# A scan layer with a routed expert layer: answer rows read from tags in the scattered rows, half of the final sums on TensorE, increments regrouped by DMA

### Which function is being tuned?

```python
# layer 1: a state-space scan, 32 heads of 8 columns, 64 states, chunks of 32 tokens
x = x + ssd(layernorm(x))
    dA = dt * A                                   # per token and head
    L = exp(segsum(dA))                           # decays inside a chunk
    Y = einsum(C, B, L, x*dt) + C @ carried_state * exp(cumsum(dA)) + D*x
    ... Y @ out_w.T + out_b
# layer 2: 16 experts of width 176, 4 per token, and a shared expert of width 704
x = x + moe(layernorm(x))
    probs = softmax(x @ gate_w.T); topk_w, topk_idx = top_k(probs, 4)
    topk_w = topk_w / topk_w.sum()
    out = shared(x) * sigmoid(x @ gate_vec.T) + sum_j topk_w[j] * expert[topk_idx[j]](x)
```

### Which lines change?

- Each row of the normalised copy in DRAM gets two tag columns before it and two behind it, which hold four row numbers of `y_dram`, one for each of the token's four choices. Choice j is scattered as a span of the row (`SPANS`) that starts or ends so that the slot's largest tag is the answer row of that choice. VectorE reads the tags of each gathered tile with a maximum and takes the maximum with a row of its own for empty slots. The one-hot matrices, their bursts and their copies are left out.
- The regrouping of the increments goes through DRAM: a store of `da`, then four loads in another order. The ScalarE copies are left out.
- The final sums of the even tiles go to TensorE, as matmuls with diagonal matrices of the weights, which ScalarE makes; VectorE adds their result. The loads of the answers are grouped differently in their semaphores.

```diff
+XW = D + 4
+SPANS = ((0, D + 2), (1, D + 2), (2, D + 3), (2, D + 4))
+PLACE = (1, 0, 2, 3)
+LOADS = [(q, q + 1) for q in range(4)] + [(q, q + 2) for q in range(4, NT, 2)]
+DUMP = XT * P
...
+        "tags": np.stack([DUMP + s * T + np.arange(NT)[None, :] * P + r[:, None] for s in (1, 0, 2, 3)], 2).reshape(P, 4 * NT),
+        "starts": np.broadcast_to(np.tile([a for a, _ in SPANS], NT), (P, NT * TOPK)),
+        "dumps": np.arange(XTP)[None, :] * P + r[:, None],
...
+        da_d = nc.dram_tensor("da_dram", (PAIRS, P, 2, H), F32, kind="Internal").ap()
...
             sp.dma_start(rcst[:, :], rcst_in).then_inc(rconsts_in, 16)
+            sp.wait_ge(rconsts_in, 16)
+            for a, i in ((0, 0), (2 + D, 2)):
+                sp.dma_start(xn2_d.rearrange("(q p) d -> p q d", p=P)[:, :, a:a + 2],
+                             rconst("tags").rearrange("p (q t) -> p q t", t=4)[:, :, i:i + 2]).then_inc(tags_stored, 16)
             sp.wait_ge(rows_zeroed, 1)
...
                 if u < PAIRS:
+                    sp.wait_ge(da_made, u + 1)
+                    sp.dma_start(da_d[u], da[:, u % 2]).then_inc(da_stored[u % 2], 16)
+                    sp.wait_ge(da_stored[u % 2], 16 * (u // 2 + 1))
+                    if u >= 2:
+                        sp.wait_ge(daq_lo_made, u - 1)
+                    for a in range(HQ):
+                        src = da_d[u].rearrange("(c l) b (a g) -> a l b c g", c=C, a=HQ)
+                        sp.dma_start(daq[L * a:L * a + L, u % 2], src[a]).then_inc(daq_in[u % 2], 16)
                     sp.wait_ge(xdt_made, u + 1)
...
-                pool.wait_ge(daq_made, C * HQ * (u + 1))
+                pool.wait_ge(daq_in[u % 2], 16 * HQ * (u // 2 + 1))
...
-            def by_quarter(u):
-                act.wait_ge(da_made, u + 1)
-                if u >= 2:
-                    act.wait_ge(daq_lo_made, u - 1)
-                for a in range(HQ):
-                    for c in range(C):
-                        nc.scalar.copy(daq[L * a:L * a + L, u % 2, :, c, :],
-                                       da[L * c:L * c + L, u % 2, :, a * HG:(a + 1) * HG]).then_inc(daq_made, 1)
...
-                    pool.indirect_dma_start(out=xs_d, out_offset=bass.IndirectOffsetOnAxis(ap=slot_i[:, i:i + 1], axis=0),
-                                            in_=xg[:, 2 + q % 2, :], in_offset=None).then_inc(x_scattered[q % 2], 16)
+                    a, b = SPANS[j]
+                    pool.indirect_dma_start(out=xs_d.rearrange("r (w o) -> (r w) o", o=1),
+                                            out_offset=bass.IndirectOffsetOnAxis(ap=slot_i[:, i:i + 1], axis=0),
+                                            in_=xg[:, 2 + q % 2, a:b], in_offset=None).then_inc(x_scattered[q % 2], 16)
...
-            def one_hots(h):
-            ...
-            def y_rows():
...
-            def slot_rows(n):
-                pe.wait_ge(hot_made, 2 * (n + 1))
-                pe.wait_ge(s_added, 2 * n + 2)
-                for i in range(PB):
-                    last = nc.tensor.matmul(bank[7][:, 0:XTP], hot_p[:, n % 2, i, :], hot_t[:, n % 2, i, :],
-                                            start=(i == 0), stop=(i == PB - 1))
-                last.then_inc(slot_rows_made, 1)
-                pe.wait_ge(slot_rows_copied, n + 1)
...
+            def read_tags(k, slot):
+
+                tags = xg[:, slot, :].rearrange("p (a b) -> p a b", b=2)[:, 0:D // 2 + 2:D // 2 + 1, :]
+                nc.vector.tensor_reduce(column(tag_f, k), tags, AX.XY, ALU.max).then_inc(tags_read, 1)
+
+            def y_rows(k):
+                dve.wait_ge(tags_read, k + 1)
+                nc.vector.tensor_tensor(column(y_row, k), column(tag_f, k), column(rconst("dumps"), k), ALU.max).then_inc(y_rows_made, 1)
...
             def e_step(k, n, j):
                 e_gated(k, j % 2)
                 if not isinstance(k, int) or k + 2 < XT:
                     e_xlow(k + 2, j % 2)
+                    read_tags(k + 2, (j + 2) % XG)
                 e_tlow(k - 1, (j - 1) % 2)
+                if not isinstance(k, int) or k + 2 < XT:
+                    y_rows(k + 2)
...
+            act.wait_ge(e_down_made, XT)
+            for n in range(NT // 2):
+                for j in range(TOPK):
+                    i = nc.scalar.activation(diag[:, n, j, :], const("ident"), ACT.Identity, scale=wgt[:, 2 * n, j:j + 1])
+                i.then_inc(diags_made, 1)
...
-            for q in range(NT + 1):
-                for j in range(TOPK // 2):
-                    if q >= 1:
-                        join(q - 1, TOPK // 2 + j)
-                    if q < NT:
-                        join(q, j)
+            for n in range(NT // 2):
+                join(2 * n + 1, 0)
+                join(2 * n + 1, 1)
+                dve.wait_ge(pe_summed, n + 1)
+                nc.vector.tensor_tensor(res[:, 2 * n, :], bank[1 + n % 4][:, 0:D], res[:, 2 * n, :], ALU.add).then_inc(pe_sum_added, 1)
+                join(2 * n + 1, 2)
+                join(2 * n + 1, 3)
...
+            for n in range(NT // 2):
+                pe.wait_ge(diags_made, n + 1)
+                pe.wait_ge(y_in[LOAD_OF[2 * n]], 16 * (LOADS[LOAD_OF[2 * n]][1] - LOADS[LOAD_OF[2 * n]][0]))
+                if n >= 4:
+                    pe.wait_ge(pe_sum_added, n - 3)
+                for j in range(TOPK):
+                    s = PLACE[j]
+                    last = nc.tensor.matmul(bank[1 + n % 4][:, 0:D], diag[:, n, j, :], yl[:, 2 * n, s * D:(s + 1) * D],
+                                            start=(j == 0), stop=(j == TOPK - 1))
+                last.then_inc(pe_summed, 1)
```

More of the change, by code:

```diff
@@ L61 @@
 XG = 4
-BURSTS = 4
-PB = NT * TOPK // BURSTS
+XW = D + 4
+SPANS = ((0, D + 2), (1, D + 2), (2, D + 3), (2, D + 4))
+PLACE = (1, 0, 2, 3)
+LOADS = [(q, q + 1) for q in range(4)] + [(q, q + 2) for q in range(4, NT, 2)]
+LOAD_OF = [n for n, (a, b) in enumerate(LOADS) for _ in range(a, b)]
+DUMP = XT * P
 CONSTS = {}
@@ L89, in constants @@
         "tiles": np.broadcast_to(np.arange(XTP + XG), (P, XTP + XG)),
-        "iota_p": np.broadcast_to(np.arange(P), (P, P)),
-        "pair_row": np.arange(NT * TOPK)[None, :] * P + r[:, None] + 1,
-        "dump_row": ROWS + r[:, None] * XTP + np.arange(XTP)[None, :] + 1,
+        "tags": np.stack([DUMP + s * T + np.arange(NT)[None, :] * P + r[:, None] for s in (1, 0, 2, 3)], 2).reshape(P, 4 * NT),
+        "starts": np.broadcast_to(np.tile([a for a, _ in SPANS], NT), (P, NT * TOPK)),
+        "dumps": np.arange(XTP)[None, :] * P + r[:, None],
     }
@@ L123, in build @@
         rcst = sb("rcst", [P, NRC])
-        xg = sb("xg", [P, XG, D])
+        xg = sb("xg", [P, XG, XW])
         wgt = sb("wgt", [P, NT, TOPK])
@@ L131, in build @@
         slot_i = sb("slot_i", [P, NT * TOPK], I32)
-        row_f = sb("row_f", [P, XTP])
-        dump_f = sb("dump_f", [P, XTP])
+        tag_f = sb("tag_f", [P, XTP])
         y_row = sb("y_row", [P, XTP], I32)
@@ L230, in build @@
         sb("under_routing", [P, E - 4, 2, WC], F32, rt)
[L231 to L239, removed]
         oh = sb("oh", [P, NT, TOPK, E], F32, rt)
@@ L256, in build @@
         yl = sb("yl", [P, NT, TOPK * D], F32, fin)
+        diag = sb("diag", [P, NT // 2, TOPK, P], F32, fin)
         fin.close()
@@ L281, in build @@
         stage_d = y_sb[:, :, :].rearrange("p a d -> p (a d)")
-        y_d = nc.dram_tensor("y_dram", (ROWS + P * XTP, D), F32, kind="Internal").ap()
-        xs_d = nc.dram_tensor("xs_dram", (XT * P, D), F32, kind="Internal").ap()
+        da_d = nc.dram_tensor("da_dram", (PAIRS, P, 2, H), F32, kind="Internal").ap()
+        y_d = nc.dram_tensor("y_dram", (DUMP + ROWS, D), F32, kind="Internal").ap()
+        xs_d = nc.dram_tensor("xs_dram", (XT * P, XW), F32, kind="Internal").ap()
         out_v = out.rearrange("b (g p) d -> g b p d", p=P)
         xdt_d = nc.dram_tensor("xdt_dram", (NT, P, D), F32, kind="Internal").ap()
-        xn2_d = nc.dram_tensor("xn2_dram", (T, D), F32, kind="Internal").ap()
+        xn2_d = nc.dram_tensor("xn2_dram", (T, XW), F32, kind="Internal").ap()
         x_v = x.rearrange("b (g p) d -> g p b d", p=P)
@@ L322, in build @@
         da_made = sem("da_made")
-        daq_made = sem("daq_made")
+        da_stored = [sem("da_stored0"), sem("da_stored1")]
+        daq_in = [sem("daq_in0"), sem("daq_in1")]
         daq_hi_made = sem("daq_hi_made")
@@ L377, in build @@
         places_made = sem("places_made")
[L378 to L381, removed]
+        tags_read = sem("tags_read")
+        y_rows_made = sem("y_rows_made")
+        tags_stored = sem("tags_stored")
         tile_experts_known = sem("tile_experts_known")
@@ L417, in build @@
         scattered = [sem("scattered0"), sem("scattered1")]
-        y_in = [sem(f"y_in{q}") for q in range(NT)]
+        y_in = [sem(f"y_in{n}") for n in range(len(LOADS))]
         sum_made = sem("sum_made")
+        diags_made = sem("diags_made")
+        pe_summed = sem("pe_summed")
```

(61 more changed lines are left out.)

### What does the profiler show before the change?

One profiled execution on the slowest core, in us unless ns is written; L12 is line 12 of the kernel. 1 busy time (PEld: TensorE's weight loads), 2 busy tenths in 40 slices (PEclk: granted clock), 3 DMA queues, 4 the chain that ended last, 5 costly groups with the idle time before them and its releaser, 6 DMA issues.

```text
span 574.8 us, 13093 instructions
## 1 busy us (share of the span) xinstructions
PE 459.0 (80%) x4108; PEld 407.0 (71%) x4109; DVE 399.1 (69%) x973; ACT 257.0 (45%) x804; POOL 268.3 (47%) x257
## 2 busy tenths in 40 slices
PE   0779759778769577599999999799999999999300
PEld 0667544455536367589898999699999999999200
DVE  4975898999998979768676654744444444444298
ACT  2489992234225244133332444555555555555200
POOL 3445599778573300777777200044444444444300
PEclk9998895789796778699999999899999999999755
DMA  7981101011511033356655441333433433342398
GB/s 268 421 325 38 39 20 47 19 40 45 185 47 34 25 96 129 109 177 209 218 175 170 141 142 39 95 114 126 128 120 118 127 128 112 126 128 91 132 348 296
DMA packets 56619, 76.85 MB, mean 134 GB/s; under 512 B 15136, under 2 KB 46368, under 8 KB 56576
## 3 DMA queue, kind: packets, MB, share of 16 engines
q1 hardware_dynamic: 44848, 47.55, 26.0%
q0 software_dynamic: 6864, 18.75, 8.5%
q10 hardware_dynamic: 4864, 10.00, 5.6%
HBM read 40.88 MB, written 35.39 MB: 133 GB/s over the span
## 4 chain that ended last, share of the span: by engine, by line
PE 53%; DVE 24%; issue 4%; ACT 1%; POOL 1%; DMA 1%; POOLq 0%; DVEq 0%; ACTq 0%; SPq 0%
PE bank L467 39%; DVE res L1298 5%; PE bank L1567 3%; PE bank L1583 3%; PE bank L1535 2%; DVE mm L1028 2%; DVE yab L947 2%; PE bank L1510 2%; DVE tmp_s L1014 2%; DVE ybb L948 1%; DVE hot_t L1198 1%; PE bank L1398 1%; DVE t L1035 1%; PE bank L1446 1%; DVE res L1052 1%
## 5 line engine op out<-in xcount | busy, mean ns | idle before, releaser
L467 PE MATMUL bank<-wu,th_hi 88*128 (+2 forms) x664 | 154.2, 307 | 16.5 <-DVE th_lo L1222 15.8
L671 POOL DMA_INDIRECT y_dram<-y_sb,y_row x79 | 75.8, 959 | 143.7 <-ACT y_sb L915 141.7
L467 PEld LDWEIGHTS bank<-wu,th_hi 88*128 88x128 f32 (+1 forms) x664 | 112.8, 192 | 18.8 <-DVE th_lo L1222 17.4
L467 PE MATMUL bank<-wu,tx_hi 128*128 128x352 f32 (+1 forms) x416 | 113.7, 334 | 1.3 <-DVE tx_lo L1109 0.9
L467 PE MATMUL bank<-wu,th_lo 88*128 (+2 forms) x332 | 97.6, 294 | 0.0
L665 POOL DMA_INDIRECT xs_dram<-xg,slot_i x64 | 68.0, 1062 | 56.7 <-DVE slot_i L1166 34.6
L1268 DVE TENSOR_TENSOR act_h<-act_s,bank 128x176 f32<-128x176 f32 x79 | 26.7, 338 | 86.5 <-ACT act_s L903 53.7
L467 PEld LDWEIGHTS bank<-wu,tx_hi 128*128 128x128 f32 x416 | 75.2, 191 | 2.5 <-DVE tx_lo L1109 1.0
L467 PE MATMUL bank<-wu,tx_lo 128*128 128x352 f32 (+1 forms) x208 | 67.6, 325 | 0.0
L467 PEld LDWEIGHTS bank<-wu,th_lo 88*128 88x128 f32 (+1 forms) x332 | 64.2, 193 | 0.0
L903 ACT ACTIVATE act_s<-bank 128x176 f32<-128x176 f32 x79 | 25.1, 317 | 46.6 <-PE bank L467 46.5
(11 more groups left out here) (188 smaller groups left out, 991.5 us busy)
## 6 DMA issues: line engine op xcount, KB each, us to landing
xg<-xs_dram SPq DMA_DIRECT2D x79, 128.0 KB
xs_dram<-xg SPq DMA_DIRECT2D x1, 9728.0 KB, 33.7
yl<-y_dram SPq DMA_DIRECT2D x16, 512.0 KB, 8.9
stage_w<-in_w_units ACTq DMA_DIRECT2D x12, 608.0 KB, 4.3
xg<-xn_dram SPq DMA_DIRECT2D x18, 128.0 KB, 2.3
res<-in_x SPq DMA_DIRECT2D x4, 512.0 KB, 8.9
xdt_dram<-xdt SPq DMA_DIRECT2D x8, 256.0 KB, 2.1
xb<-xdt_dram SPq DMA_DIRECT2D x64, 32.0 KB, 1.9
```

The costliest lines, as they stand in the source:

```text
L467: last = nc.tensor.matmul(out_ap, a, b, start=(i == 0), stop=(i == n - 1))
L671: pool.indirect_dma_start(out=y_d, out_offset=bass.IndirectOffsetOnAxis(ap=y_row[:, k:k + 1], axis=0), in_=y_sb[:, k % 2, :], in_offset=No ...
```

### How fast was the old version?

| | us |
|---|---|
| median of 3 runs (577.82 to 582.02) | 578.29 |
| the profiled execution's own time | 576.64 |
| its span | 574.8 |
| PE busy | 459.0 (80%) |
| DVE busy | 399.1 (69%) |
| ACT busy | 257.0 (45%) |
| POOL busy | 268.3 (47%) |

### Faster or slower?

Faster: a run takes 3.2% less time than it did.

The changed kernel takes 563.08 us (median of 4 runs, 560.02 to 569.9) against 578.70 us before (median of 4, 577.82 to 582.02); the ratio is 0.968, 95% interval 0.964 to 0.972.

The account below looks back on a forecast made before the run. Limits: TensorE in the shared expert, the clear's queue in the opening, full DMA engines at the end. 578.3 - 21.8 + 1 + 4 - 2 = 559.5 us; predicted 560 us, range 549 to 572.

Parts of the forecast that it names:

- the shared expert: Shared-expert stage, TensorE the limit: a pair costs 19.2 us with its burst, 13.74 without; four pairs give back about 21.8 us.
- the opening: Opening stage: regrouping moves from ScalarE to DMA, new transfers queue with the scatter buffer's clear; net cost 4 us.
- the final sums: End of the kernel: half of VectorE's 27.7 us leaves it, but DMA engines are full too; gain 2 us at best.
- the expert tiles: TensorE-bound expert tiles: the new per-tile reading of the tags is small beside them; 1 us added.
- The winning back: Opening: after first increments 12 to 20 us late, a pace of about 5.5 us a pair wins back about two thirds.
- The other side: Scatter takes twice as long per row, or clear held up over 20 us; about 590 us; slower by over 1%: 0.07.
- The other way there: Opening: the clear is held up by more than 20 us and the kernel ends at about 590 us.

### Why was the prediction right, and which terms were off?

**The time.** 560 us was forecast, in a range of 549 to 572; 563.1 was measured (561.5 as the median without the run of 569.9). Against the profiled executions the terms do not cancel: the shared expert gave 2.0 us more than forecast, the opening cost 6.9 more, the final sums gave 1.7 less and the expert tiles cost 0.2 more, so that pair gains 12.0 us where 18.8 was forecast. By the medians the gain is 17.2 us. That the time came out within 4 us is therefore partly luck; the range of 23 us covered the miss.

**Main cause: the one-hot work left the shared-expert stage.** That TensorE is the limit there, and that the stage would give back about 21.8 us, was right; it gave 23.8 (from first low part to last turn 144.6 us before, 120.8 after, and 120.8 to 121.2 in the four other runs that have no bursts). It is shown by putting the parts back. With the matmul bursts put back alone, at double their size by mistake, the stage grew by 28.6 us for 28.4 us of bursts, so the real ones cost their full 14.2. With bursts of the right size and VectorE's one-hots together it grew by 19.9, and the kernel took 582.1 us against 561.5. The other 5.7 us are a wait that the share of busy time hides: the one-hots and the weight split stood in VectorE's order ahead of the low parts for TensorE, so that every second tile took 8.26 us and not 6.9 (four times 1.4 us make 5.6). The forecast had both in one number, since it compared whole periods (19.2 against 2 x 6.87 us) and not the bursts' own 3.54 us; that is why it came close without naming the wait. The last 3.9 us were not isolated by a run; the chains put 2.2 of them on the copies behind the bursts, 0.7 on three short routing steps, and 0.4 on the first tile's block of matmuls, which ran at a granted clock of 0.71 and not 0.65.

**The opening: the mechanism right, its net cost mis-sized.** The forecast said that the store of the increments would wait behind the clear, that GpSimd would stand in order behind it for 12 to 20 us, and that a faster pace would win back two thirds, for a net cost of 4 us. The delay was 16.3 us (first increments at 54.4 and not 38.1 us), well inside. The increments were made at 30.3 us and the store landed at 50.05, and two waits fill that time: SyncE was still issuing the clear until 34.1 us, and the store, issued then, took 15.9 us to land. VectorE stood as well, which the forecast doesn't have: it waited 12.1 us for the buffer that the store was reading.

The winning back was the step that failed. The faster pace came as estimated, 5.4 us for a pair of tiles (forecast 5.5) against 6.9 before, but only up to the sixth pair. There SyncE's queue set it: for each pair it issues a store, waits 1.9 us for it, spends 2.5 us on issuing four loads and 0.6 on the store of the scan's input. The last two steps took 14.9 us against 15.1 before, as GpSimd then had the scan's first masks and other work of its own in its order and waited for no increments. So 7.4 of the 16.3 us came back, less than half and not two thirds, and the last increments were 8.9 us late. The forecast's 4 us was also the low end of its own figures, since a third of 12 to 20 us is 4 to 6.7. The shared expert started 10.9 us later; the 2 us between lie in the scan, which from the last increments to the shared expert took 126.5 us before, 128.5 after and 126.1 to 131.1 over all the runs, so no cause is put to them.

That the clear and its place in the queue are the cause is confirmed three ways: with the regroup back on ScalarE the kernel took 554.6 us, with the clear cut in pieces and issued behind the scan's loads 549.8, and with only the tags moved from ahead of the clear to behind it 554.4 (556.8 over all four runs), each against 561.5. So the regroup by DMA cost this kernel 7.0 us as it was placed. Without the clear ahead of it, it was 4.7 us faster than ScalarE's copies with the clear in one piece (549.8 against 554.6); ScalarE's copies with the clear in pieces were not run, so it is not shown which regroup is the better one.

The first store took 15.9 us to land behind the clear and at most 2.9 us without it. The Trainium skill, page "DMA: Bandwidth & Descriptors", section "Queues, rings and completion order", says that on each DMA engine the descriptors of one issuer's ring are consumed in ring order; the trace agrees, since the store landed at 50.05 us, just behind the rest of the clear at 49.9. Its section "Anatomy of one DMA — SWDGE (gpsimd) path" puts the fixed cost of a transfer that GpSimd issues at about 2 us, most of it the receipt of the write. The stores here are issued by SyncE, and the other seven, of 32 KB each, took a median of 1.9 us.

**The expert tiles.** 1 us was forecast for the reading of tags, and the stage is 1.2 us longer (183.5 against 182.3). The six other runs with tags took 184.3 to 186.0 us for it, so 1.2 is the low end of what was measured, and how much of it is the tags is not shown. VectorE's two new operations of 0.15 us a tile (23 us in all with 79 tiles) leave TensorE busy for 119.6 of 120 us there.

**The final sums.** 2 us at best were forecast, since the DMA engines are full as well; the stage got 0.3 us shorter (33.8 to 33.5), although VectorE's busy time in it fell from 27.1 to 17.6 us. DMA share and rate stayed (0.95 at 309 GB/s before, 0.96 at 312 after). With the sums back on VectorE alone the stage took 34.8 us and the kernel 567.0, 5.4 us more than with the sums halved. The trace puts 1.3 us of them into the stage itself, which is hardly more than its scatter from run to run; the rest lies in no stage that this edit touches and stays open. So the forecast's limit of the stage, the DMA engines, fits the traces, but its "2 us at best" for the kernel is not confirmed.

**The other side.** The way to a slower kernel, a scatter that takes twice as long with its odd offsets, did not come: 64 issues took 68.3 us of GpSimd's time after and 68.0 before. From the first issue to the last the scatter took 96.6 us and not 89.1, the 7.5 us being longer waits for the loads of its rows, and at 337.5 us it still lay inside the shared expert. The other way there, a clear held up by more than 20 us, didn't come either: it landed at 48.0 us and not 38.5.

**The ledger.** +10.9 (opening and scan), -23.8 (shared expert), +1.2 (expert tiles), -0.3 (sums) make the -12.0 us between the two profiled spans.

### What carries over to other kernels?

Compare whole periods of a repeating stage, with and without the part that will go: that catches the waits that the part causes on another engine, which its own busy time does not. Before moving copies to a DMA queue, look at what is already queued there at that moment; a large transfer with no hurry (here a 10 MB clear, through at 49.9 us and first needed at 240.9) belongs behind the urgent ones, as it holds up both their landing and their issue. When a faster pace is to win back a delay, ask for how many steps the faster part stays the limit: here six of eight pairs. Two edits that look independent can meet in a queue: here tags of 32 KB, and the wait for their constants, ahead of the clear held the increments back by 7.4 us.

### What did the runs show of the hardware?

A float32 matmul leaves two records in the trace, so 32 records of 128x80 were 16 matmuls and took 3.54 us; an edit sized by the record count came out double (7.10 us for 64 records). The two tag transfers, 4,096 pieces of 8 bytes, landed 4.2 and 7.0 us after their issue, with nothing large ahead of them. Issuing a transfer can hold the issuing engine as well: the 0.4 MB rest of the clear, behind its 10 MB, kept SyncE for 15.75 us, and for 19.6 us in the kernel before. Rearranging 32 KB by four loads of 32-byte pieces took 2.0 to 3.0 us to land each, but 2.5 us of issuing on SyncE for the four.
